# The last layer's attention, output projection and residual in one stage

**Profile.** One profiled execution on the slowest core, in us unless ns is written; L12 is line 12 of the kernel. 1 busy time (PEld: TensorE's weight loads), 2 busy tenths in 40 slices (PEclk: granted clock), 3 DMA queues, 4 the chain that ended last, 5 costly groups with the idle time before them and its releaser, 6 DMA issues. The chain is left out here.

```text
span 4252.7 us, 64524 instructions
## 1 busy us (share of the span) xinstructions
PE 3343.7 (79%) x23016; PEld 2465.8 (58%) x23016; DVE 2041.9 (48%) x3232; ACT 1573.0 (37%) x3016; POOL 569.3 (13%) x342
## 2 busy tenths in 40 slices
PE   7998966588886545868878729938879999998978
PEld 6787855243342444734334325626768888887867
DVE  3333237676673640667767300127846666663201
ACT  4323321266565212326656502112124444443312
POOL 0011334100000000000000030024431111112300
PEclk9999987699998776969999859969989999999989
DMA  6211147745441134985444043347652222211055
GB/s 227 83 49 64 35 135 245 130 71 74 69 64 37 45 65 138 319 166 71 71 68 70 13 167 101 123 160 221 191 153 65 84 65 84 75 55 67 30 149 148
DMA packets 428040, 451.52 MB, mean 106 GB/s; under 512 B 99870, under 2 KB 352737, under 8 KB 425329
## 3 DMA queue, kind: packets, MB, share of 16 engines
q1 hardware_dynamic: 424752, 440.79, 39.9%
q0 software_dynamic: 3072, 7.83, 0.6%
HBM read 248.75 MB, written 190.89 MB: 103 GB/s over the span
## 5 line engine op out<-in xcount | busy, mean ns | idle before, releaser
L1462 DVE TENSOR_REDUCE a_pm<-a_SC 128x2 f32<-128x1024 f32 (+3 forms) x640 | 694.3, 1116 | 328.3 <-PE a_SC L1309 193.6
L1422 ACT ACTIVATE a_pT<-a_ST 128x512 f32<-128x512 f32 (+2 forms) x1280 | 642.2, 555 | 420.4 <-PE a_ST L1350 264.7
L909 PE MATMUL a_O<-a_v,a_pT 128*128 128x128 f32 (+1 forms) x2816 | 416.1, 295 | 0.0
L952 ACT ACTIVATE a_prob<-a_SC,a_nmax 128x1024 f32<-128x1024 f32 (+7 forms) x288 | 225.6, 783 | 498.9 <-DVE a_nmax L994 467.5
L1309 PE MATMUL a_SC<-a_ks,a_qs 64*128 64x512 f32 (+3 forms) x1536 | 321.6, 443 | 105.8 <-DMA a_qs<-a_zeros 61.7
L1341 PE MATMUL a_ST<-a_qs,a_ks 64*128 64x512 f32 (+3 forms) x1536 | 298.1, 409 | 114.5 <-ACT a_pT L1422 101.2
L909 PEld LDWEIGHTS a_O<-a_v,a_pT 128*128 128x128 f32 x2816 | 373.8, 192 | 11.6
L883 PE MATMUL a_SC<-a_kp,a_qp 128*128 128x512 f32 (+2 forms) x1344 | 348.8, 392 | 29.2 <-DVE a_kp L1027 22.9
L1364 PE MATMUL a_OT<-a_pT,a_vp 128*32 128x512 f32 (+3 forms) x3072 | 343.7, 520 | 27.3 <-ACT a_osb L1427 21.6
L1309 PEld LDWEIGHTS a_SC<-a_ks,a_qs 64*128 64x128 f32 x1536 | 145.2, 199 | 364.7 <-issue 177.9
L994 DVE TENSOR_REDUCE a_nmax<-a_SC 128x1 f32<-128x1024 f32 (+7 forms) x288 | 232.3, 807 | 153.3 <-PE a_SC L886 80.1
(11 more groups left out here) (221 smaller groups left out, 4874.3 us busy)
## 6 DMA issues: line engine op xcount, KB each, us to landing
a_qs<-q_parts SPq DMA_DIRECT2D x192, 128.0 KB, 6.3
a_ks<-k_parts SPq DMA_DIRECT2D x192, 128.0 KB, 6.9
n_g<-g SPq DMA_DIRECT2D x32, 512.0 KB, 6.7
r_w<-in_re_w SPq DMA_DIRECT2D x16, 1024.0 KB, 8.4
q<-n_fin SPq DMA_DIRECT2D x64, 256.0 KB, 3.3
a_q<-q SPq DMA_DIRECT2D x32, 512.0 KB, 4.3
o<-a_o SPq DMA_DIRECT2D x256, 64.0 KB, 1.5
n_o<-o SPq DMA_DIRECT2D x32, 512.0 KB, 8.0
```

The lines of the kernel that those rows point to most:

```text
L909: last = pe.matmul(O[k][:], pT[:, k, b, :], vt[:, u, b, :], start=(b == 0), stop=(b == nb[s] - 1))
L952: act.activation(prob[:, k, 0:nb[s] * P], SC[k][:, 0:nb[s] * P], ACT.Exp, bias=nmax[:, k:k + 1], accum_out=rsum[:, s % 4:s % 4 + 1]).then_ ...
L1422: act.activation(dst, src, ACT.Exp).then_inc(e_ready, 1)
L1462: dve.tensor_reduce(dst, src, AX, ALU.max).then_inc(sc_used, 1)
```

**Timings so far.**

- Time before, median of 3 runs: 4260.84 us (4257.27 to 4270.9)
- The profiled execution's own time: 4254.49 us
- Its span in the profile: 4252.7 us
- Mean granted TensorE clock, share of full speed: 0.898
- PE busy (matmul): 3343.7 us, 79%
- PEld busy (weight load): 2465.8 us, 58%
- DVE busy: 2041.9 us, 48%
- ACT busy: 1573.0 us, 37%
- POOL busy: 569.3 us, 13%

**Task.**

```python
k = jnp.repeat(k, NH // NKV, axis=1)          # 8 query heads, 4 key heads
v = jnp.repeat(v, NH // NKV, axis=1)
scale = 1.0 / jnp.sqrt(jnp.float32(D))        # D = 128
attn = jnp.einsum('bhtd,bhsd->bhts', q, k) * scale
attn = jnp.where(causal, -jnp.inf, attn)
attn = jax.nn.softmax(attn, axis=-1)
out = jnp.einsum('bhts,bhsd->bhtd', attn, v)
s = out.transpose(0, 2, 1, 3).reshape(b, t, NH * D) @ Wo
...
g = _silu(_L3_ffn_ref(xn, ...))
x = x + s * g
```

**Modification.**

`a3` and `n4` become one stage, `grouped_attention_stage`, which runs after `f3`. The functions of the old `n4` and the tensor `o3` are gone. A step is still one query block of one head, but the steps go by pairs of query blocks (2k and 2k+1), for both heads of a key head in turn. All scores are fp32r in two parts, the pieces of 128 columns too. ScalarE copies every transposed piece of P as its high part, VectorE subtracts for the rest. The V product has V stationary and P moving, 256 columns for the two query blocks (128 for the last key block), in three fp32r products, and gives the output already transposed. The inverse row sums are spread over a 128x256 tile by two transposes, ScalarE copies them from PSUM to SBUF, and VectorE multiplies the output with them. The output is cut in two parts (ScalarE, GpSimd) and projected in three fp32r products by the head's rows of `Wo`, one pair of steps later; VectorE adds the sums of the key heads in SBUF, and GpSimd does the multiplication with `g` and the addition of `x`. TensorE's scores lead the V product by four steps, and the transposes follow the scores by one. The lines left out (`...`) are the other buffers and semaphores, the loads and stores, the cuts of q, k and v into parts, and the removed stage.

```diff
--- before.py
+++ after.py
@@ -86,215 +86,6 @@
...
-                 o_chunks=0, g_in=None):
-
-    st = Stage(nc, name)
...
 
+def grouped_attention_stage(nc, name, consts, qT, kT, v, w_o, x_in, g_in, x_out, batches, groups):
...
+    st = Stage(nc, name)
+    with st.ctx:
+        H = 2
+        SU = H * QB
+        NS = groups * SU
+        R = H + 2
+        W2 = 2 * P
+        pT = [st.sb(f"pT{x}", [P, 2, QB, W2], F32R) for x in range(2)]
+        rinv = st.sb("rinv", [P, 2, 2])
+        rT = st.sb("rT", [P, W2])
+        oT = st.sb("oT", [P, 2, W2])
+        op = [st.sb(f"op{x}", [P, 2, W2], F32R) for x in range(2)]
+        acc = st.sb("acc", [P, QB, D])
+        SC = [st.ps(f"SC{k}", (P, S)) for k in range(2)]
+        T = [st.ps(f"T{k}") for k in range(2)]
+        O = st.ps("O", (P, 2, W2))
+        SO = st.ps("SO", (P, 2, D))
...
+        NP = NS // 2
+        NQ_ = NS // 4
+        def where(s):
+            u, r = divmod(s, SU)
+            k, r = divmod(r, 4)
+            return u, k, r // 2, r % 2
+        nb = [2 * where(s)[1] + where(s)[3] + 1 for s in range(NS)]
+        ng = [(b + 3) // 4 for b in nb]
+        gbase = [sum(ng[:s]) for s in range(NS + 1)]
+        G = gbase[NS]
+        assert G % 2 == 0
+        SC_AT, T_AT, LEAD_IN, CUT_AT = 6, 5, 6, SU + 3
+        CUTS = (0, H, 1, H + 1)
+        def steps(eng, step):
+            for r in range(-LEAD_IN, 0):
+                step(0, r, True)
+            with eng.Fori(0, batches - 1) as i:
+                for r in range(NS):
+                    step(i, r, True)
+            for r in range(NS):
+                step(batches - 1, r, False)
+        def at(part, i, s, n, more, *rest):
+            if 0 <= s < n:
+                part(i, s, *rest)
+            elif s >= n and more:
...
+        def parts_of(u, r):
+            if r < H:
+                return qp[0][:, u % 2, r], qp[1][:, u % 2, r]
+            if r == H:
+                return kp[0][:, u % 2], kp[1][:, u % 2]
+            return [vp[x][:, u % 2].rearrange("p b n -> p (b n)") for x in range(2)]
...
+        @block.tensor
+        def _(pe):
+            pe.wait_ge(consts_in, 48)
+            def scores(i, s):
+                n, k = i * NS + s, s % 2
+                u, pair, h, a = where(s)
+                qb = 2 * pair + a
+                if s % 2 == 0 and s % SU < 2 * H:
+                    pe.wait_ge(lo_ready, i * (groups * R) + u * R + h + 2)
+                pe.wait_ge(p_ready, n + 1)
+                w = nb[s] * P
+                for lo in range(0, w, 512):
+                    hi = min(w, lo + 512)
+                    for x, y in PAIRS:
+                        last = pe.matmul(SC[k][:, lo:hi], qp[x][:, u % 2, h, qb * P:(qb + 1) * P], kp[y][:, u % 2, lo:hi],
+                                         start=(x, y) == PAIRS[0], stop=(x, y) == PAIRS[-1] and hi < w)
+                    if hi == w:
+                        last = pe.matmul(SC[k][:, w - P:w], identb[:], mask[:], start=False, stop=True)
+                last.then_inc(s_ready, 1)
+            def transposes(i, s):
+                n, k = i * NS + s, s % 2
+                pe.wait_ge(p_ready, n + 1 + 2)
+                for g in range(ng[s]):
+                    m = gbase[s] + g
+                    pe.wait_ge(pt_lo, i * G + m + 1)
+                    for b in range(g * 4, min(nb[s], g * 4 + 4)):
+                        last = pe.transpose(T[m % 2][:, b % 4 * P:(b % 4 + 1) * P], prob[:, k, b * P:(b + 1) * P], ident[:])
+                    last.then_inc(t_ready, 1)
+            def attend(i, p, half):
+                u, pair, h, _ = where(2 * p)
+                n = i * NP + p
+                if half == 0:
+                    if p % (SU // 2) == 0:
+                        pe.wait_ge(lo_ready, i * (groups * R) + (u + 1) * R)
+                    pe.wait_ge(o_used, n + 1)
+                kbs = 2 * pair + 2
+                for b in range(kbs)[half * kbs // 2:(half + 1) * kbs // 2]:
+                    if b == half * kbs // 2 or b == 4:
+                        pe.wait_ge(pt_lo, i * G + gbase[2 * p + 1] + b // 4 + 1 + 2)
+                    a = 1 if b == kbs - 1 else 0
+                    for x, y in PAIRS:
+                        pe.matmul(O[:, 0, a * P:W2], vp[x][:, u % 2, b, :], pT[y][:, p % 2, b, a * P:W2],
+                                  start=b == 0 and (x, y) == PAIRS[0], stop=b == kbs - 1 and (x, y) == PAIRS[-1])
+                if half == 1:
+                    pe.wait_ge(r_ready, n + 1)
+                    for a in range(2):
+                        last = pe.transpose(O[:, 1, a * P:(a + 1) * P], rinv[:, p % 2, a:a + 1].broadcast_to([P, P]), ident[:])
+                    last.then_inc(o_ready, 1)
+            def project(i, p):
+                u, _, h, _ = where(2 * p)
+                n = i * NP + p
+                if p == 0:
+                    pe.wait_ge(wo_lo, 1)
+                pe.wait_ge(op_lo, n + 1 + 2)
+                if h == 0:
+                    pe.wait_ge(so_used, i * NQ_ + p // 2 + 1)
+                for a in range(2):
+                    for x, y in PAIRS:
+                        last = pe.matmul(SO[:, a, :], op[x][:, p % 2, a * P:(a + 1) * P], wop[y][:, u * H + h, :],
+                                         start=h == 0 and a == 0 and (x, y) == PAIRS[0], stop=h == H - 1 and a == 1 and (x, y) == PAIRS[-1])
+                last.then_inc(projected, 1)
+            def step(i, r, more):
+                at(scores, i, r + SC_AT, NS, more)
+                if r % 2 == 0:
+                    at(attend, i, (r + 2) // 2, NP, more, 0)
+                else:
+                    at(attend, i, (r + 1) // 2, NP, more, 1)
+                if r % 2 == 1:
+                    at(project, i, (r - 1) // 2, NP, more)
+                at(transposes, i, r + T_AT, NS, more)
+            pe.sem_inc(o_ready, 2)
+            pe.sem_inc(t_ready, 2)
+            pe.sem_inc(projected, 2)
+            steps(pe, step)
...
+            def exps(i, s):
+                n, k = i * NS + s, s % 2
+                act.wait_ge(m_ready, n + 1)
+                act.wait_ge(t_ready, i * G + (gbase[s - 1] + 2 if s else 0))
+                act.activation(prob[:, k, 0:nb[s] * P], SC[k][:, 0:nb[s] * P], ACT.Exp, bias=nmax[:, k:k + 1],
+                               accum_out=rsum[:, s % 8:s % 8 + 1]).then_inc(p_ready, 1)
+            def turned(i, s):
+                p, a = divmod(s, 2)
+                act.wait_ge(o_ready, i * NP + p + 1)
+                for g in range(ng[s]):
+                    m = gbase[s] + g
+                    lo, hi = g * 4, min(nb[s], g * 4 + 4)
+                    act.wait_ge(t_ready, i * G + m + 1 + 2)
+                    act.copy(pT[0][:, p % 2, lo:hi, a * P:(a + 1) * P],
+                             T[m % 2][:, 0:(hi - lo) * P].rearrange("p (b q) -> p b q", q=P)).then_inc(pt_hi, 1)
+            def inverses(i, p):
+                n = i * NP + p
+                act.wait_ge(o_ready, n + 1 + 2)
+                act.wait_ge(o_used, n + 1)
+                act.copy(rT[:], O[:, 1]).then_inc(rt_copied, 1)
+            def outputs(i, p):
+                n = i * NP + p
+                act.wait_ge(o_used, n + 1 + 1)
+                act.wait_ge(projected, n + 1)
+                act.copy(op[0][:, p % 2], oT[:, p % 2]).then_inc(op_hi, 1)
...
+            def step(i, r, more):
+                if r % 2 == 1:
+                    at(inverses, i, (r + 1) // 2, NP, more)
+                at(turned, i, r + T_AT, NS, more)
+                at(exps, i, r + SC_AT, NS, more)
+                if r % 2 == 1:
+                    at(outputs, i, (r + 1) // 2, NP, more)
+                at(cuts, i, r + CUT_AT, NS, more)
...
+            def maxima(i, s):
+                n, k = i * NS + s, s % 2
+                dve.wait_ge(s_ready, n + 1)
+                dve.tensor_reduce(nmax[:, k:k + 1], SC[k][:, 0:nb[s] * P], AX, ALU.max, negate=True).then_inc(m_ready, 1)
+            def inverses(i, p):
+                dve.wait_ge(p_ready, i * NS + 2 * p + 2 + 2)
+                dve.reciprocal(rinv[:, p % 2, :], rsum[:, 2 * p % 8:2 * p % 8 + 2]).then_inc(r_ready, 1)
+            def turned(i, s):
+                p, a = divmod(s, 2)
+                for g in range(ng[s]):
+                    m = gbase[s] + g
+                    lo, hi = g * 4, min(nb[s], g * 4 + 4)
+                    dve.wait_ge(pt_hi, i * G + m + 1)
+                    cols = (slice(None), p % 2, slice(lo, hi), slice(a * P, (a + 1) * P))
+                    dve.tensor_tensor(pT[1][cols], T[m % 2][:, 0:(hi - lo) * P].rearrange("p (b q) -> p b q", q=P), pT[0][cols],
+                                      ALU.subtract).then_inc(pt_lo, 1)
+            def normalise(i, p):
+                n = i * NP + p
+                dve.wait_ge(o_ready, n + 1 + 2)
+                dve.wait_ge(op_lo, n + 1)
+                dve.wait_ge(rt_copied, n + 1)
```

(87 more changed lines are left out.)

148 lines of the change are left out of this document (added).

**Forecast.** The prediction took TensorE to bound both joined stages: 4261 us, minus 183 for the removed stage, plus 75 of TensorE work, 23 of longer pipeline and 10 of waits, gives 4186 us, between 4145 and 4240 us.

**Outcome.** The kernel now needs 2.6% less time.

| | before | after |
|---|---|---|
| Median of the timed runs | 4263.52 us | 4150.78 us (4143.21 to 4157.74, 4 runs) |
| Ratio to before, 95% interval | | 0.9735 (0.9709 to 0.9761) |
| Span of the profiled execution | 4252.7 us | 4156.0 us |
| Mean granted TensorE clock | 0.898 | 0.893 |

The change made the kernel 113 us faster; the prediction was 4186 us, and the measured time lies inside its range, near the low edge.

The account below looks back on a forecast made before the run.

Parts of the forecast that it names:

- the removed time: Last stage, at the end of the path: 17 us of waiting for first loads and 166 us of work, together 183 us.
- the growth of the joined stage: Joined attention stage against the old one: 75 us of TensorE work, 23 us of longer pipeline, 10 us of waits.
- TensorE sets the step of both attention stages: TensorE bounds both joined stages; its step goes from 2.64 to about 2.95 us, with VectorE and ScalarE below it.
- the prediction's strongest way to a slower kernel: Transposed P passing ScalarE, then VectorE, sets a 3.4 us step: 195 us more, about 4295 us; slower by over 0.3%: 0.06.
- TensorE's added work: Joined stage: net 4.7 us more on TensorE for each of 16 key heads, 75 us.
- The term that failed: V product, per key head: from 144 instructions at 0.13 us to 120 at 0.122 us, 4.1 us less.
- the projection: Moved into the joined stage as 48 instructions at 0.122 us, 5.9 us for each key head.
- the transposes of the inverse sums: Joined stage, per key head: 16 transposes at 0.15 us, 2.4 us more on TensorE.
- TensorE's idle time: Joined stage: waits between TensorE, VectorE and ScalarE may cost another 10 us; no gain from fewer waits counted.
- The ends of the joined stage: Longer pipeline, with six steps of lead and a drain with update and store: 20 to 25 us more, 23 in the sum.
- The assumption on narrow products: In the joined stage, fp32r products with 128 columns take no longer than those with 256.
- the other case: 128-column products take twice the time: 24 to 36 instructions per key head add about 50 us, the gain remains.

**Why the prediction was right in direction and range, and where its sum was off.**

**The main cause.** The kernel is 113 us faster because the last stage, which took 182.4 us at the end of the program (17 us of them waiting for its first loads), is gone, and the attention stage that took over its projection and residual became only 67.2 us longer (693.1 to 760.3 us). 182.4 - 67.2 = 115.2 us. Of the 182.4 us, TensorE was busy 149.5 and idle 33, and 38 of the busy ones were the transposes of the attention output, which now comes out of the product already transposed. The prediction had this cause and the removed time right (183 us), and put the growth of the joined stage at 108 us. It forecast 4186 us, and 4150.8 us were measured.

**TensorE sets the step of both attention stages: right.** A step is one block of 128 queries of one head; a stage has 256, 16 for each key head. In the changed kernel TensorE is busy 576.7 of 587 us. With two of three products of the projection left out, and all other engines' work kept, the joined stage was 42.8 us shorter. With VectorE relieved of its subtraction of P (busy 234 us in place of 380) at the price of a slower V product on TensorE, it was 17.6 us longer. A stage held by ScalarE and VectorE, the prediction's strongest way to a slower kernel (a step of 3.4 us, 4295 us), would have gained little from the first and would have become faster by the second.

**TensorE's added work: mis-sized, too small.** The prediction had 4.7 us for each of 16 key heads, 75 us. Measured is 2.827 against 2.437 us of busy time in a step, 6.2 us for a key head, 100 us. The term that failed is the V product, which was to cost 4.1 us less for a key head: 144 instructions at 0.13 us before, from a group's busy time divided by its count, against 120 at 0.122 us. Such groups overlap: over 500 us of the old attention their busy times add up to 606 us, where TensorE was busy 464 us. In runs of 12 and 14 of the old instructions the timeline shows 0.117 to 0.118 us for a weight load.

Counted from the start of a matmul to the start of the next, idle time left out, over 14 key heads of each trace, the V product takes 17.4 us of a key head in the old attention once it has the new order, and 15.5 us in the changed kernel (V stationary, P moving with 256 columns, three fp32r products). That is 2 us less, not 4.1. By the same count the projection takes 6.4 us (5.9 in the prediction), the transposes of the inverse sums 1.3 us (2.4), and the scores 0.6 us more (0.5); the new order by itself made TensorE busy 0.4 us more in a key head (551.6 against 545.9 us in 224 steps). The count gives the end of a run to it or to its follower by what comes next, so kernels of one order are compared; in the kernel before, with the other order, it gives 15.3 us to the product and 1.7 us more to transposes and mask. Put back to plain fp32, with V still stationary, the product cost 17.6 us in the stage.

A page of the Trainium skill ("FP8 and Floating Point Precision", section "TensorE Precision Notes") says that true FP32 takes four passes through the array. The times agree: the old projection's plain fp32 product with 256 columns appeared as two instructions of 0.22 us, 0.44 us together, and an fp32r matmul with 512 columns in the feed-forward stage started 0.23 us after the one before it, so about 0.115 us go to 256 columns in one pass, and 0.44 us is about four times that.

**TensorE's idle time: the wrong sign.** The prediction let the 0.2 us of idle time in a step stand and added 10 us for new waits. The idle time fell from 0.196 to 0.051 us in a step, 37 us over 256 steps. The change also gives TensorE a new order and a greater lead, and the sum counted no gain from that. In the old order (scores of step s+2, transposes of s+1, product of s) the transposes of a long block stood behind too little work to cover its maximum and its exponentials:

```profile
3652.30 1.22 DVE L994 TENSOR_REDUCE a_nmax<-a_SC 128x1 f32<-128x1024 f32 x1 [0.81 <-PE a_SC L886]
...
3653.64 1.11 ACT L952 ACTIVATE a_prob<-a_SC,a_nmax 128x1024 f32<-128x1024 f32 x1 [1.77 <-DVE a_nmax L994]
...
3654.90 1.09 PE L899 MATMUL a_T<-a_ident,a_prob 128*128 128x128 f32 x8 [0.97 <-ACT a_prob L952]
```

The changed kernel has the product between scores and transposes, so that two turns of the product (halves of a pair's) lie between a block's scores and its transposes in place of one, and has it late enough for the copies of P to be done. Both are needed. In the old attention, with four buffers of transposed P and the product between scores and transposes, the stage went from 693.1 to 668.2 us; with the order changed and no later product it took 729.5 us, and with the later product in the old order 781.6 us (one run each). In the changed kernel, the products one step earlier brought the idle time back to 0.163 us and the stage to 801.1 us. So about 25 of the 113 us could be had without joining the stages, and the median of that kernel was 18 us below the one before (ratio 0.9956, 0.994 to 0.9972).

**The ends of the joined stage: mis-sized, too large.** A longer pipeline with a drain was put at 23 us. Outside the 256 steps the joined stage has 23.8 us (760.3 - 256 x 2.877), the old attention had 19.1 us (693.1 - 256 x 2.633), so the growth is 4.7 us. The longer lead and drain were paid for by an earlier start: the first scores ran 7.4 us after the stage's first issue in place of 15.1 us, since they wait for one query head and the key head alone.

**The assumption on narrow products: right.** Products of fp32r with 128 columns took no longer than those with 256: in the steady part 306 of the V product had 48.1 us of busy time and 1237 of the wide form 191.9 us, 0.157 and 0.155 us for each, and from start to start 0.11 and 0.12 us. The price that the prediction put on the other case, 50 us for 24 to 36 instructions at twice the time, is too low for 36: over 16 key heads at 0.122 us they are 47 us for 24 and 70 us for 36.

The errors add up: 25 us more work, 37 us less idle time, 10 us of new waits that didn't come and 18 us less at the ends, together 40 us less than the 108 us forecast, and 67 us were measured. That the forecast was off by only 35 us is in part luck, as the errors had both signs: with the work sized right and the other terms as they stood, it would have been 4211 us, 60 us too high. What stays open is the gap of a few microseconds between this account and the medians, which is of the size of the scatter of the stages in front. No run has the joined stage in the old order, so how much of the 37 us the order and distance gave there, and how much the pairs of query blocks, is known from the old attention alone.

**What to carry to other kernels.**

Look whether a stage that only reads back, transposes and projects what an earlier stage wrote can be joined to it, above all where the product can give its output already in the right layout: here 182 us of a stage became 100 us of TensorE's work. The 37 us of idle time that the new order closed came on top, and 25 us of gain could be had without joining. Place the late product of a software pipeline between the scores and the transposes that consume the exponentials, and leave a full step for the copies; test order and distance together, since each alone made this kernel 36 to 88 us slower. Cost a matmul by the distance from its start to the next start, in runs as short as its own will be (0.12 us within a run and 0.13 us on average in the projection's runs of six), not by a group's mean (which is a latency) or by busy time over count (in which groups overlap).

**What the runs showed of the hardware.**

The pace of fp32r matmuls with 128 or 256 columns was nearly the same, 0.11 and 0.12 us from start to start in the V product, and so was that of their weight loads: 24 of its loads, 21 for 256 columns and 3 for 128, in 2.91 us at the end of the changed kernel:

```profile
4142.44 2.91 PEld L1032 LDWEIGHTS a_O<-a_pT,a_vp 128*128 128x128 f32 x24 [0.52 <-DVE a_oT L1160]
```

A narrow product in this stage is therefore hardly cheaper than one of twice the width, and what three products with the narrow block cost is set by their number. The Trainium skill, in "TensorE: Matmul & The Clock Gate", section "LDWEIGHTS (loading the stationary operand)", gives the time of a load in ns as its columns divided by 1.2, by which 128 columns would take an estimated 107 ns. The trace records 192 ns for a single load of the V product; the loads follow each other every 121 ns here, which is near the page's figure, and each matmul that was taken out of the projection was worth 99 ns. The same page's section "Part 4: PE-mode transpose" has about 275 ns for a 128x128 bf16 transpose in a kernel. The trace's mean for the fp32 transposes of P agrees, 276 ns, but it is a latency: 8 of them in a row took 1.09 us.
